# VectorE's row weights written between one-hot pairs in a recommender kernel

**Profiler page.** How to read it: one execution, slowest core, us unless ns; L and a number is a source line. 1 busy time by engine, 2 the same in 40 slices (tenths; PEclk the granted TensorE clock), 3 DMA queues, 4 the chain that set the end, 5 groups by cost and what they waited for, 6 DMA issues and landing times. The chain is left out here.

```text
span 913.6 us, 22995 instructions
## 1 busy us (share of the span) xinstructions
PE 810.4 (89%) x7403; PEld 638.8 (70%) x7403; DVE 631.0 (69%) x2148; ACT 443.1 (48%) x1460; POOL 624.1 (68%) x662
## 2 busy tenths in 40 slices
PE   3778998999999997999899998999899989999971
PEld 2466777877777775877677776777677767777431
DVE  8588998867777675777577676777577767766251
ACT  4125554455555553555455554555455545555310
POOL 6487777777777777777777777777777777750001
PEclk9879999999999999999999999999999999999985
DMA  7232222233333224222222232322332322220000
GB/s 170 28 43 34 37 33 35 36 37 38 37 38 36 36 37 39 37 36 36 38 37 39 36 39 36 38 38 36 39 38 35 38 37 37 37 21 2 1 0 0
DMA packets 45637, 33.05 MB, mean 36 GB/s; under 512 B 17965, under 2 KB 35245, under 8 KB 45485
## 3 DMA queue, kind: packets, MB, share of 16 engines
q0 software_dynamic: 18944, 19.31, 21.4%
q1 hardware_dynamic: 26397, 11.50, 5.2%
q10 hardware_dynamic: 144, 0.41, 0.1%
HBM read 31.07 MB, written 0.11 MB: 34 GB/s over the span
## 5 line engine op out<-in xcount | busy, mean ns | idle before, releaser
L477 POOL DMA_INDIRECT hist<-in_L_rec_mat_table,idx_ring x416 | 428.6, 1030 | 137.8 <-issue 126.5
L847 ACT ACTIVATE t<-ps_z,z_bias 128x102 f32<-128x102 f32 (+12 forms) x1024 | 257.9, 362 | 257.3 <-PE ps_z L620 257.1
L620 PE MATMUL ps_z<-hist_t,w_row 128*128 128x102 f32 (+12 forms) x2048 | 254.1, 278 | 44.3 <-issue 42.7
L620 PEld LDWEIGHTS ps_z<-hist_t,w_row 128*128 128x128 f32 x2048 | 239.8, 193 | 54.0 <-issue 52.0
L1131 DVE TENSOR_SCALAR one_hot<-cat_rows,cat_id 125x256 bf16<-125x256 f16 x1024 | 214.8, 296 | 10.7 <-issue 5.9
L1176 DVE SCALAR_TENSOR_TENSOR w_row<-w_raw,cur_t,w_base 128x256 f32<-128x256 f32 x512 | 211.4, 473 | 0.9
L676 PEld LDWEIGHTS ps_hist<-cat_part,one_hot 125*128 125x128 bf16 x2048 | 175.1, 100 | 45.0 <-issue 33.9
L662 PE MATMUL ps_z<-t,w_sb 128*128 128x403 f32 (+3 forms) x512 | 206.1, 526 | 0.0
L477 POOL DMA_INDIRECT hist<-in_L_rec_cat_table,idx_ring x160 | 170.6, 1066 | 48.8 <-issue 48.5
L676 PE MATMUL ps_hist<-cat_part,one_hot 125*128 125x192 bf16 x2048 | 192.8, 248 | 2.8 <-ACT hist_t L858 2.1
L1116 DVE TENSOR_REDUCE hist<-ps_hist 128x128 f32<-128x384 f32 x128 | 71.1, 555 | 115.6 <-PE ps_hist L676 92.8
(11 more groups left out here) (168 smaller groups left out, 404.1 us busy)
## 6 DMA issues: line engine op xcount, KB each, us to landing
cat_rows<-cat_slots SPq DMA_DIRECT2D x128, 62.5 KB
hist<-in_L_rec_mat_table,idx_ring POOLq DMA_INDIRECT x416, 3.4
hist<-in_L_rec_cat_table,idx_ring POOLq DMA_INDIRECT x160, 2.6
mw<-in_L_rec_mlp_w SPq DMA_DIRECT2D x1, 768.0 KB
w_raw<-in_L_rec_lau_w SPq DMA_DIRECT2D x1, 512.0 KB, 5.7
mw<-in_L_rec_mlp_w SPq DMA_DIRECT2D x1, 512.0 KB
tok_raw<-in_r_mask ACTq DMA_DIRECT2D x1, 400.0 KB, 3.2
tok_raw<-in_r_historical_mid SPq DMA_DIRECT2D x1, 400.0 KB, 4.1
```

The lines of the kernel that those rows point to most:

```text
L477: pool.indirect_dma_start(dst, None, table[:, :], bass.IndirectOffsetOnAxis(idx, axis=0)).then_inc(done, 16)
L620: last = pe.matmul(ps_z1[z.two][m][:, at:at + width], w_row[:, z.two, g, m * P:(m + 1) * P], hist_t[:, z.pair, g, first:first + width], st ...
L847: last = act.activation(t1[:, z.two, m, at:at + width], ps_z1[z.two][m][:, at:at + width], ACT.Tanh, scale=0.5, bias=z1_bias[:, m, bass.ds ...
```

**Timings so far.**

| what | value |
|---|---|
| median of 3 runs | 919.0 us (918.58 to 920.36) |
| profiled execution, own time | 916.08 us |
| its span | 913.6 us |
| TensorE busy (matmul) | 810.4 us, 89% |
| VectorE busy | 631.0 us, 69% |
| GpSimd busy | 624.1 us, 68% |
| ScalarE busy | 443.1 us, 48% |
| granted TensorE clock, mean | 0.972 |

**Computes.**

```python
u = user_table[uid]
cur = concat([mat_table[mid], cat_table[cat]], 1)                            # 512 x 128
hist = concat([mat_table[historical_mid], cat_table[historical_cat]], 2)     # 512 x 200 x 128
comb = concat([cur_e, hist, cur_e - hist, cur_e * hist], 2)
h = sigmoid(comb @ lau_w1 + lau_b1)       # 256 wide
h = sigmoid(h @ lau_w2 + lau_b2)          # 128 wide
aw = (h @ lau_w3 + lau_b3)[..., 0]
scores = softmax(where(mask == 1, aw, NEG)) * mask
lau, hmean = sum_t(scores * hist), sum_t(mask * hist) / sum_t(mask)
x = bn(concat([u, cur, lau, hmean], -1))  # then three layers, each after bn and leaky relu
```

**Modification.** The four `w_row` operations of quarter t-1 leave the end of VectorE's tick t. One of them follows each second one-hot operation of quarter t, the last one behind the eighth. The signal that the one-hots are ready stays on the eighth one-hot operation, the signal that the weights are ready on the fourth `w_row`. The arithmetic and the number of operations are the same. In the one tick past the last quarter the four still run at the end.

```diff
+            def row_weights(z, g):
+
+                if g == 0:
+                    wait(dve, z1_done, M1 * (z.q - 1))
+                weights_of = dve.scalar_tensor_tensor(out=w_row[:, z.two, g, :], in0=w_prod,
+                                                      scalar=cur_t[:, bass.ds(z.row(g), 1)],
+                                                      in1=w_base[:, :], op0=ALU.mult, op1=ALU.add)
+                if g == G - 1:
+                    weights_of.then_inc(w_row_ready, 1)
...
                     for chunk in range(KC):
                         last = dve.tensor_scalar(one_hot[:, t.two, chunk, 0:count * P],
                                                  cat_rows[:, t.load, 0:count * P],
                                                  cat_id[0:KP, chunk:chunk + 1], None, ALU.is_equal)
+                        if chunk % 2 == 1 and t.ago(1).within:
+                            row_weights(t.ago(1), chunk // 2)
                     last.then_inc(one_hot_ready, 1)
...
                 z = t.ago(1)
-                if z.within:
-                    wait(dve, z1_done, M1 * (z.q - 1))
+                if z.within and not t.within:
                     for g in range(G):
-                        last = dve.scalar_tensor_tensor(out=w_row[:, z.two, g, :], in0=w_prod,
-                                                        scalar=cur_t[:, bass.ds(z.row(g), 1)],
-                                                        in1=w_base[:, :], op0=ALU.mult, op1=ALU.add)
-                    last.then_inc(w_row_ready, 1)
+                        row_weights(z, g)
```

**Forecast.** TensorE was taken to pace the loop, with GpSimd's gathers the next floor. Removing 0.93 us of idle time in 29 units gives 27 us, so 919 - 27 = 892 us, between 882 and 908.

**Effect.** Run time went down by 3.1%.

| | before | after |
|---|---|---|
| median | 919.23 us (918.58 to 920.36, 4 runs) | 890.09 us (888.54 to 893.21, 4 runs) |
| ratio, 95% interval | | 0.9686 [0.9657, 0.9715] |
| span of the profiled execution | 913.6 us | 891.4 us |
| its mean granted clock | 0.972 | 0.958 |

The change took 29.1 us off the median. The traces show less of it, 913.6 - 891.4 = 22.2 us: the profiled execution before took 916.08 us, less than any of its four runs in the table, and the one after took 893.21 us, the longest of its four. Their mean granted clocks differ too.

What follows compares the result with a forecast made beforehand.

Steps and rivals of the forecast that it cites:

- this chain: VectorE, once a unit: row weights wait behind the pooled result, which waits 2.14 us for TensorE; first layer idles 0.93 us.
- the 0.93 us of idle time in the bracket: TensorE's idle time ahead of the first layer, once a unit; the forecast said the change removes it.
- 29 units at the full gain: Of 32 units, some at the start paced otherwise, 29 counted at 0.93 us each: 27 us.
- The later one-hots: VectorE: one-hots end 1.25 us later, in the tightest tick at 522.15 against TensorE's load at 522.30 us; nothing charged.
- The feared cost of mixing: VectorE alternating two kinds of operation loses 0.4 us in each of 128 ticks: 51 us, giving 943 us; slower given 0.08.
- The gathers: GpSimd, the next floor: last gather issued at 814.5 us, TensorE's last transposes 32 us later; a 27 us gain just fits.

**Why the forecast of 892 us held, and which of its terms were off.**

**The main cause.** The row weights stood in VectorE's queue behind the pooled result, which once a unit waits for TensorE; TensorE then waited for the row weights. Taking them out of that one place gave the gain. With the row weights moved in that tick alone the kernel took 891.1 us, as with the full change (890.09 us); with them moved in the three other ticks alone it took 926.2 us, against 921.6 us before. The forecast named this chain, and it holds, although the profile filed the gap under "issue".

**The gain of a unit was sized too small.** The forecast took the 0.93 us of idle time in the bracket. Start to start, the first layer came 2.42 us behind the category product before and 1.32 us after, so the delay was 1.10 us, and a steady unit went from 23.96 to 22.82 us, by 1.14 us. The bracket is short because the modelled end of the matmuls before it reaches past the point at which the next one can start: in a tick without waiting, the first layer starts before the modelled end of the category product (501.94 against 500.62 + 1.49 = 502.11 us).

**The number of units was sized too large.** The forecast counted 29 units at the full gain; 29.1 us at 1.10 us a unit are 26 to 27. In the two traces 22 units between 185 and 855 us gained 24.5 us together, while the five units in which the loop turns back, once in four units, gained none: 139.2 us before, 139.4 us after. TensorE's pause at the turn is the same, 2.54 us on average before and 2.57 us after, but behind it the granted clock mostly held at 1.00 in the traced execution before and fell to about 0.5 in the one after. That this belongs to the change is not shown. The kernel after also has a run with the mean clock of the traced execution before, 0.972, and its span of 886.8 us lies 26.8 us below 913.6 us; and with the row weights moved in the tick of the pooled result alone the five units took 134.4 us. In the early units, from 40 to 200 us, the transposes waited 11.1 us for gathers after and 6.3 us before; in the four other orders that were traced this wait was 1.0 to 13.5 us, so it varies without a cause shown here.

**The number was partly luck.** Too small a gain in too many units came out near the truth, 27 us forecast and 29.1 us measured. The chain behind it was not luck, as the runs with the move in the tick of the pooled result alone (891.1 us) and in the other three alone (926.2 us) show.

**The later one-hots cost nothing measurable.** The forecast found them 0.15 us ahead of their load in the tightest tick and charged nothing; in the trace it is 0.18 us. That margin understates the room. With all four row weights ahead of the one-hots these ended 0.34 us later still in that tick, and the weight load waited, but a steady unit stayed at 22.82 us.

**The feared cost of mixing is not there.** The strongest way to a slower kernel was VectorE losing 0.4 us a tick by alternating two kinds of operation. Eight one-hots and four row weights take 511.23 - 507.94 = 3.29 us mixed, and 504.85 - 501.50 = 3.35 us in two blocks. Mixing also brings nothing: with one unmixed block behind the one-hots the kernel took 887.25 us.

**The gathers did not bind at the end.** The forecast expected the gain to fit under them, with 32 us between the issue of the last gather and TensorE's last transposes; 8.3 us are left. They did not slow either: their busy time went from 428.6 + 170.6 = 599.2 us to 436.5 + 164.3 = 600.8 us, as the profile's groups show. The Trainium skill (SBUF — State Buffer, "Who interferes with whom") lists the one-hots' kind of VectorE operation among those that can contend with GpSimd in some modes; these two sums show no effect of the new order. In the four other orders that were traced the sum was 573.8 to 597.2 us, and no run shows why.

**What to carry to other kernels.**

In the queue of an engine that takes its operations in program order, look for the operation that waits for the consumer of a later one: here VectorE waited for TensorE with TensorE's next operand still behind that wait. Compare start-to-start distances of a waiting and a waiting-free tick, since the idle time in the bracket understated the delay (0.93 against 1.10 us), and "issue" can hide a wait on another engine. Here a margin read at the weight load was a lower bound, as the load could slip without moving the multiplication.

**What the hardware showed that was not expected.**

A pause of TensorE of the same length was followed by either clock level. Before, pauses of 2.69, 2.73, 2.38, 2.19 and 2.69 us at the loop's turn left the clock at 1.00, but for a stretch near 355 us; after, pauses of 2.61, 2.43, 2.64, 2.35 and 2.83 us were each followed by some 3 to 7 us near 0.5. The runs do not settle what decides it. Ahead of those pauses TensorE had one gap a unit in the kernel before and none in the kernel after; but with the change in the tick of the pooled result alone it had only one, of 0.31 us, and of its five pauses those of 1.97 and 2.32 us left the clock at 1.00, while 2.42, 2.54 and 3.06 us did not. All of this is one execution of each kernel. The spread of the changed kernel's runs goes with the clock: spans of 886.8, 887.4, 888.9 and 891.4 us at mean clocks of 0.972, 0.971, 0.969 and 0.958.

The pause itself comes once in four units, where the program branches back, in every kernel here. The Trainium skill (Runtime: NRT & Kernel Launch, "Instruction fetch mechanics") says that a taken branch to code outside the current window makes the engine fetch it before it goes on; the pauses agree in place, but no run here shows the fetch.
